# Attention residual on ScalarE and VectorE instead of GpSimd, with another order of row tiles in an eight-core sandwich block

### What does this kernel compute?

```python
def _layernorm(x):                       # eps 1e-5, no gain, no offset
    return (x - mean(x)) / sqrt(var(x) + eps)

def attn(a):                             # parameter tokens: K (4096x1024), V (4096x1024)
    g = gelu(a @ K.T)                    # exact gelu
    w = g / norm(g, axis=-1) * sqrt(4096)
    return w @ V

def ffn(a):                              # a_prev: the row before it in its sequence, zero for the first
    xr = mu_r * a + (1 - mu_r) * a_prev
    xk = mu_k * a + (1 - mu_k) * a_prev
    return sigmoid(xr @ W_r.T) * (square(relu(xk @ W_k.T)) @ W_v.T)

x = x + _layernorm(attn(_layernorm(x)))  # x: 4 x 8192 x 1024, f32
x = x + _layernorm(ffn(_layernorm(x)))
```

### What was edited?

`TILES` puts a second chunk of four tiles ahead of the short ones, and `HALO` and `HV` move one chunk later. In the first chunk the values begin with tiles 2 and 3, and the wait for all GELUs stands ahead of tile 0. The residual leaves GpSimd: ScalarE now writes x - mean * r from the loaded x into `yb`, and VectorE adds a * r from PSUM (`attn_sum`). The PSUM pair is therefore released by VectorE (`s_x1`) instead of ScalarE (`s_yat`). `ln2_rows(0, 0)` moves from ahead of the second chunk's first GELU to behind its third, some later rows move by a few key blocks, and the input loads of chunk 1 wait for K block 5 instead of the first pieces of K.

```diff
--- before.py
+++ after.py
@@ -21,9 +21,9 @@
 
 
 
-TILES = [4, 3, 3, 3, 3, 4, 4, 4, 4]
-HALO = 1
-HV = 4
+TILES = [4, 4, 3, 3, 3, 3, 4, 4, 4]
+HALO = 2
+HV = 5
 NCH = len(TILES)
 FIRST = [sum(TILES[:c]) for c in range(NCH)]
 N1 = [n + (c == HALO) for c, n in enumerate(TILES)]
@@ -282,7 +282,7 @@
                                        in_=ln2d[128 - LPAD + 512 * c:128 + 512 * (c + 1), :]
                                        ).then_inc(s_lnT[c % 2], 16)
 
-            sp.wait_ge(s_k0[3], 16)
+            sp.wait_ge(s_k[5], 16)
             for i in range(2):
                 load_xa(1, i)
             for i in range(2, N1[1]):
@@ -408,12 +408,6 @@
                 pool.dma_start(out=V_sb[:, j * 4096:(j + 1) * 4096],
                                in_=vv[j * 128:(j + 1) * 128, :]).then_inc(s_v[j], 16)
 
-            def residual(n):
-                pool.wait_ge(s_xr[n % 2], 16 * (n // 2 + 1))
-                pool.wait_ge(s_yat, n + 1)
-                pool.tensor_tensor(out=yb[n % 2], in0=yb[n % 2], in1=xr[n % 2], op=ALU.add
-                                   ).then_inc(s_x1, 1)
-
 
             roots = 0
 
@@ -463,7 +457,6 @@
             for c in range(NCH):
                 if c == 1:
                     attn_root(0, 2)
-                    residual(2)
                     ln2_root(0, 1)
                 if c > 0:
                     attn_root(c - 1, TILES[c - 1] - 1)
@@ -471,10 +464,8 @@
                         ln2_root(0, 2)
                     if c == HV + 1:
                         attn_root(HV, TILES[HV])
-                    residual(BASE[c - 1] + TILES[c - 1] - 1)
                     ln2_root(c - 1, TILES[c - 1] - 1)
                     if c == HV + 1:
-                        residual(BASE[c] - 1)
                         ln2_root(HV, TILES[HV])
                 if c == NCH - 1:
                     load_weights()
@@ -482,9 +473,7 @@
                     for i in range(N1[1]):
                         ln1_root(1, i)
                     attn_root(0, 0)
-                    residual(0)
                     attn_root(0, 1)
-                    residual(1)
                     ln2_root(0, 0)
                     continue
                 for w in range(TILES[c]):
@@ -493,10 +482,8 @@
                     for i in ln1_during(c, w):
                         ln1_root(c + 1, i)
                     if w >= 1:
-                        residual(BASE[c] + w - 1)
                         ln2_root(c, w - 1)
             attn_root(NCH - 1, NT[-1] - 1)
-            residual(NTALL - 1)
             ln2_root(NCH - 1, NT[-1] - 1)
             for u in range(32):
                 out_root(u)
@@ -582,9 +569,9 @@
                 for s in keys:
                     if s == 28 and w == 0 and c > 0:
                         square_sums(c)
-                    if c == 0 and w == 0 and s % 4 == 0:
+                    if c == 0 and w == (2 if s < 24 else 0) and s % 4 == 0:
                         pe.wait_ge(s_v[s // 4], 16)
-                    if w == 0:
+                    if w == (2 if c == 0 else 0):
                         pe.wait_ge(s_gel, c * NSB + s + 1)
                     for h in range(2):
                         i = pe.matmul(bank[:, h * 512:(h + 1) * 512],
@@ -604,15 +591,17 @@
                     pe.wait_ge(s_l1T[0], 16 * ln1T_upto(B1[c] + N1[c] - 1, 0))
                     pe.wait_ge(s_l1T[1], 16 * ln1T_upto(B1[c] + N1[c] - 1, 1))
                 if c == 1:
-                    pe.wait_ge(s_yat, 2)
+                    pe.wait_ge(s_x1, 2)
                 for s in range(NSB):
                     scores(c, s)
                 if c == 0:
-                    pe.wait_ge(s_gel, NSB)
+
 
 
                     for j in range(6):
-                        for w in (0, 2, 3):
+                        for w in (2, 3, 0):
+                            if j == 0 and w == 0:
+                                pe.wait_ge(s_gel, NSB)
                             values(0, w, range(4 * j, 4 * j + 4))
                         if j == 0:
                             square_sums(0)
@@ -625,7 +614,7 @@
                         values(0, w, range(24, NSB))
                     continue
                 for w in range(NT[c]):
-                    pe.wait_ge(s_yat, BASE[c] + w - 1)
+                    pe.wait_ge(s_x1, BASE[c] + w - 1)
                     if w < TILES[c]:
                         values(c, w, range(NSB))
                     else:
@@ -648,7 +637,7 @@
                 if c == 0:
                     for h in range(2):
                         pe.wait_ge(s_w["r"][h], 16)
-                    pe.wait_ge(s_yat, NTALL)
+                    pe.wait_ge(s_x1, NTALL)
                 pe.wait_ge(s_mix, 16 * c + 16)
                 for t in range(4):
                     u = 4 * c + t
@@ -717,8 +706,9 @@
                     if stores_upto(n - 2, n % 2):
                         act.wait_ge(s_x1st[n % 2], 16 * stores_upto(n - 2, n % 2))
                     act.wait_ge(s_n2, n - 1)
-                act.activation(out=yb[n % 2], in_=attn_bank(n), func=AF.Identity,
-                               bias=st[:, 21:22], scale=st[:, 20:21]).then_inc(s_yat, 1)
+                act.wait_ge(s_xr[n % 2], 16 * (n // 2 + 1))
+                act.activation(out=yb[n % 2], in_=xr[n % 2], func=AF.Identity,
+                               bias=st[:, 21:22]).then_inc(s_yat, 1)
 
             def ln2_rows(c, t):
                 n = BASE[c] + t
@@ -746,17 +736,19 @@
                     act.activation(out=gT[:, s * 512:s * 512 + COLS[c]],
                                    in_=ps_s[use % 3][:, 0:COLS[c]], func=AF.Gelu
                                    ).then_inc(s_gel, 1)
-                    if c == 1 and s == 3:
+                    if c == 1 and s == 2:
+                        ln2_rows(0, 0)
+                    if c == 1 and s == 4:
                         attn_rows(0, 2)
-                    if c == 1 and s == 6:
+                    if c == 1 and s == 7:
                         ln2_rows(0, 1)
-                    if c > 0 and s == (7 if c == 1 else 4):
+                    if c > 0 and s == (9 if c == 1 else 4):
                         attn_rows(c - 1, TILES[c - 1] - 1)
-                    if c == 1 and s == 10:
+                    if c == 1 and s == 14:
                         ln2_rows(0, 2)
                     if c == HV + 1 and s == 6:
                         attn_rows(HV, TILES[HV])
-                    if c > 0 and s == (20 if c == 1 else 13):
+                    if c > 0 and s == (24 if c == 1 else 13):
                         ln2_rows(c - 1, TILES[c - 1] - 1)
                     if c == HV + 1 and s == 18:
                         ln2_rows(HV, TILES[HV])
@@ -765,7 +757,6 @@
                         ln1_rows(1, i)
                     attn_rows(0, 0)
                     attn_rows(0, 1)
-                    ln2_rows(0, 0)
                     continue
                 for w in range(TILES[c]):
                     if w >= 1:
@@ -881,10 +872,18 @@
                 col = t if t < TILES[c] else 4
                 dve.wait_ge(p_o, n + 1)
                 if n >= 2:
-                    dve.wait_ge(s_yat, n - 1)
+                    dve.wait_ge(s_x1, n - 1)
                 moments(st, attn_bank(n))
                 dve.tensor_scalar(out=st[:, 14:15], in0=st[:, 13:14], scalar1=l2e[:, col:col + 1],
                                   scalar2=None, op0=ALU.add).then_inc(s_vp, 1)
+
+
+            def attn_sum(c, t):
+                n = BASE[c] + t
+                dve.wait_ge(s_yat, n + 1)
+                dve.scalar_tensor_tensor(out=yb[n % 2], in0=attn_bank(n),
+                                         scalar=stp[n % 2][:, 20:21], in1=yb[n % 2],
+                                         op0=ALU.mult, op1=ALU.add).then_inc(s_x1, 1)
 
             def ln2_stats(c, t):
                 n = BASE[c] + t
@@ -1034,8 +1033,6 @@
                     ln2_stats(0, 1)
                 if c > 0:
                     attn_stats(c - 1, TILES[c - 1] - 1)
-                if c == 1:
-                    ln2_stats(0, 2)
                 if c == HV + 1:
                     attn_stats(HV, TILES[HV])
                 square(c, 0)
@@ -1043,9 +1040,14 @@
                     square(c, s)
                     if s >= 2:
                         add(c, s - 1)
-                    if c > 0 and s == 6:
+                    if c == 1 and s == 4:
+                        attn_sum(0, 2)
+                        ln2_stats(0, 2)
+                    if c > 0 and s == (12 if c == 1 else 6):
+                        attn_sum(c - 1, TILES[c - 1] - 1)
                         ln2_stats(c - 1, TILES[c - 1] - 1)
                     if c == HV + 1 and s == 10:
+                        attn_sum(HV, TILES[HV])
                         ln2_stats(HV, TILES[HV])
                 add(c, NSB - 1)
                 hi_lo(c)
@@ -1055,6 +1057,8 @@
                         ln1_stats(1, i)
                     attn_stats(0, 0)
                     attn_stats(0, 1)
```

(4 more changed lines are left out.)

### What does the profiler show before the change?

One profiled execution on the slowest core, in us unless ns is written; L12 is line 12 of the kernel. 1 busy time (PEld: TensorE's weight loads), 2 busy tenths in 40 slices (PEclk: granted clock), 3 DMA queues, 4 the chain that ended last, 5 costly groups with the idle time before them and its releaser, 6 DMA issues.

```text
span 1260.7 us, 18822 instructions; the slowest of 8 cores (1254.0 to 1260.7 us)
## 1 busy us (share of the span) xinstructions
PE 1233.5 (98%) x5990; PEld 583.4 (46%) x5990; DVE 793.9 (63%) x1354; ACT 418.1 (33%) x581; POOL 320.0 (25%) x358
## 2 busy tenths in 40 slices
PE   4999999999999999999999999999999999999997
PEld 2444554554645544444444444444444444444443
DVE  4661597784875867843863674387448566766634
ACT  2321431422423324322422332241144344434442
POOL 4000403213123033022103102211325333443343
PEclk9999999999999999999999999999999999999999
DMA  9999413313224041244123303324964444344231
GB/s 173 197 171 154 138 64 84 117 31 104 68 58 135 10 109 59 84 102 126 42 50 101 109 9 101 92 77 70 205 167 145 132 123 135 119 133 121 99 134 67
DMA packets 95729, 132.86 MB, mean 105 GB/s; under 512 B 67584, under 2 KB 67584, under 8 KB 92944
## 3 DMA queue, kind: packets, MB, share of 16 engines
q1 hardware_dynamic: 91888, 108.32, 29.9%
q0 software_dynamic: 3600, 23.07, 11.1%
q10 hardware_dynamic: 144, 0.26, 0.1%
HBM read 96.48 MB, written 42.21 MB: 110 GB/s over the span
## 4 chain that ended last, share of the span: by engine, by line
PE 97%; POOL 1%; issue 1%; DMA 1%; ACT 0%; DVE 0%; SPq 0%; POOLq 0%; DVEq 0%; ACTq 0%
PE ps_s L543 36%; PE ps_o L590 32%; PE ps_k L644 9%; PE ps_r L659 9%; PE ps_v L684 8%; PE ps_e L590 2%; DMA xr<-xin 1%; PE ps_v L674 0%; POOL yb L414 0%; PE ps_o L520 0%; ACT yb L720 0%; POOL K_sb L398 0%; ACT gT L746 0%; ACT ln1b L694 0%; POOL stp L423 0%
## 5 line engine op out<-in xcount | busy, mean ns | idle before, releaser
L543 PE MATMUL ps_s<-ln1T,K_sb 128*128 128x512 bf16 (+2 forms) x2304 | 454.7, 361 | 2.9 <-ACT gT L746 1.8
L590 PE MATMUL ps_o<-V_sb,gT 128*128 128x512 bf16 x1920 | 418.1, 379 | 0.0
L543 PEld LDWEIGHTS ps_s<-ln1T,K_sb 128*128 128x128 bf16 x2304 | 227.7, 99 | 228.7 <-issue 24.1
L590 PEld LDWEIGHTS ps_o<-V_sb,gT 128*128 128x128 bf16 x1920 | 187.2, 98 | 224.3
L746 ACT ACTIVATE gT<-ps_s 128x512 bf16<-128x512 f32 (+2 forms) x288 | 157.7, 549 | 280.1 <-PE ps_s L543 279.9
L913 DVE TENSOR_TENSOR tmp<-gT 128x512 f32<-128x512 bf16 (+2 forms) x279 | 190.0, 681 | 79.3 <-ACT gT L746 65.1
L921 DVE TENSOR_TENSOR acc<-acc,tmp 128x512 f32<-128x512 f32 (+2 forms) x279 | 176.6, 633 | 0.9
L423 POOL TENSOR_TENSOR st<-st,half 128x1 f32<-128x1 f32 x62 | 44.9, 725 | 427.5 <-DVE st L875 333.9
L659 PE MATMUL ps_r<-Wr_sb,xrT 128*128 128x512 bf16 x512 | 115.7, 379 | 0.0
L684 PE MATMUL ps_v<-Wv_sb,kaT 128*128 128x512 bf16 x496 | 112.1, 379 | 0.0
L644 PE MATMUL ps_k<-xkT,Wk_sb 128*128 128x512 bf16 x512 | 111.8, 379 | 0.0
(11 more groups left out here) (99 smaller groups left out, 723.1 us busy)
## 6 DMA issues: line engine op xcount, KB each, us to landing
xr<-xin SPq DMA_DIRECT2D x32, 512.0 KB, 5.2
x1s<-yb SPq DMA_DIRECT2D x32, 512.0 KB, 3.0
x1b<-x1s SPq DMA_DIRECT2D x32, 512.0 KB, 3.3
out<-x1b SPq DMA_DIRECT2D x31, 512.0 KB, 2.7
xa<-xin SPq DMA_DIRECT2D x27, 512.0 KB, 6.0
ln2d<-ln2b SPq DMA_DIRECT2D x33, 256.0 KB, 2.3
V_sb<-vv POOLq DMA_DIRECT2D x8, 1024.0 KB, 79.3
K_sb<-kT POOLq DMA_DIRECT2D x7, 1024.0 KB, 36.0
```

Of the source, the lines that this page charges most:

```text
L543: i = pe.matmul(ps_s[use % 3][:, 0:COLS[c]], K_sb[:, o + d * 128:o + d * 128 + 128], ln1T[:, d * 512:d * 512 + COLS[c]], start=(d == 0), s ...
L590: i = pe.matmul(bank[:, h * 512:(h + 1) * 512], gT[:, s * 512 + o:s * 512 + o + 128], V_sb[:, s * D + h * 512:s * D + (h + 1) * 512], star ...
```

### How fast was the old version?

| what | value |
|---|---|
| time, median of 3 | 1260.85 us |
| the profiled execution: time, span of its slowest core (core 7) | 1261.95 us, 1260.7 us |
| spans of the eight cores | 1254.0 to 1260.7 us |
| mean granted TensorE clock, cores 0 to 3 and 4 to 7 | 0.994 to 0.998, 0.992 |
| TensorE busy | 1233.5 us (98%) |
| VectorE, ScalarE, GpSimd busy | 793.9, 418.1, 320.0 us (63%, 33%, 25%) |
| share of TensorE in the chain that ended last | 97% |
| first score matmul of core 7 | 20.35 us |

### What did the forecast say?

TensorE, busy 98% of the span, was taken to bound the kernel, so only its waits could be won: 1.1 + 1.8 = 2.9 us, 1260.85 - 2.9 = 1257.95 us. Forecast 1257.9 us, range 1254.5 to 1261.0.

### Did it help?

New time over old: 0.9938, so faster.

The changed kernel takes 1252.39 us (median of 4 runs, 1251.85 to 1254.49), against 1260.85 us before, so by the medians 8.5 us less; the ratio is 0.9938, 95% interval 0.9918 to 0.9957. Runs in which one die stayed at a much lower clock (one of the kernel before beside this result, 1481.37 us, and ten beside the experiments) are left out of all times.

What follows compares the result with a forecast made beforehand.

Steps and rivals of the forecast that it cites:

- three waits of TensorE that would go: First chunk's values (1.1 us) and two places where a score matmul waits for a GELU (1.8 us): all go, 2.9 us.
- the rest of the change: 78 us taken from GpSimd and 40 us put on VectorE: worth nothing by themselves, as both engines have idle time.
- this term, sized at 1.2 us: Start of chunk 2, core 7: the ln2 row comes earlier through a quicker VectorE addition, removing a 1.20 us wait.
- the later input loads would stay hidden: Input loads of chunk 1, issued later: should stay hidden behind other work; no gain or loss counted.
- The wait of 1.1 us ahead of the first values: First chunk's values wait for the last GELU: 1.1 us goes, since tiles 2 and 3 need no ring bank.
- The wait of 0.6 us at the start of chunk 1: Start of chunk 1: the score matmul's wait goes because the ln2 row moves behind the third GELU; 0.6 us.
- VectorE's later release of a PSUM pair: End of a tile's values: release about 1.3 us later than ScalarE's row, mostly fitting, least surely in short chunks.
- the way to about 1265 us that the forecast feared: Short-chunk tiles: VectorE's late sum makes TensorE wait a microsecond or so for the bank; any slower result had chance 0.11.
- the forecast had 2.3 us of these 4.1: Start of chunk 2: the ln2 row comes earlier by about 1.15 us for each of two tiles on the way.

### Why was the prediction wrong?

The forecast added up three waits of TensorE that would go, 1.1 us at the first chunk's values and 0.6 and 1.2 us at the starts of chunks 1 and 2, and put the rest of the change at nothing. It had the direction right, 2.9 us instead of the measured 8.5, and its range began 2.1 us above the measured 1252.39 us.

- **The main cause.** About half of the gain is one place, the start of the chunk behind the halo chunk (the chunk that carries the extra row; before, this is the start of chunk 2). ScalarE works in order, and the ln2 row (the second layernorm) of the last tile but one stood ahead of the next chunk's first GELU; on core 0 TensorE filled its three PSUM banks, waited 2.56 us, and then ran at a granted clock of 0.50 (1.2 GHz) from about 227 to 230 us of the trace. That stage took 46.0 us before and 41.6 us after. With that one row moved behind the third GELU and nothing else changed, the kernel took 1255.1 us instead of 1259.4 us: 4.4 us less, and the clock stayed at 1.00.
- **The step that failed: this term, sized at 1.2 us, with nothing for the clock behind the wait.** It was taken from core 7, the slowest core of the profiled execution. Cores 4 to 7 ran 7.5 to 7.7 us of the chunk ahead at a granted clock of 0.81; TensorE came later to the boundary there, found a wait of 1.2 us and kept its clock. Cores 0 to 3 had no such stretch in that chunk and waited 2.6 us, and on three of them the clock then fell to 0.50, which cost 1.8 us more; on core 1 it did not fall. The time is that of the slowest core, so one core whose clock falls is enough for it. The slowest core's trace hid the cost that the other executions have. The missing part is 4.4 - 1.2 = 3.2 us.
- **The second step that failed: that the later input loads would stay hidden and be worth nothing.** They are worth 2.3 us (1257.2 us with that line alone against 1259.5 us). Loaded early, 2 MB of x go beside the first blocks of K; the large K loads then land 33 to 37 us after their issue instead of 28 to 31 us, and TensorE waits for K: 2.1 us in three pieces on one core where the early loads were put back into the changed kernel. On core 7 before, slowed to 0.81, no wait for K was left to see. Part of the gain is given back in the profiled execution of the changed kernel, where six of eight cores wait 0.3 to 1.2 us for V in the first values; with the same loads and the old residual the traces of the experiments show no such wait, or 0.4 us on one core. What makes that difference was not tried.
- **What was right.** The wait of 1.1 us ahead of the first values went by starting with tiles that need no ring bank. The wait of 0.6 us at the start of chunk 1 went too. VectorE's later release of a PSUM pair cost nothing: no wait for a bank is in the trace, so the way to about 1265 us that the forecast feared did not come true.
- **What the residual's move is worth.** Nothing by itself that these runs can tell. It shortens the chain from attention row to ln2 row (at the boundary of the main cause the row begins 0.8 us behind the first score matmul instead of 4.9 us; the forecast had 2.3 us of these 4.1) and so removes the same waits: alone it gave 1254.4 us against 1259.5 us, 5.1 us for the 4.4 + 0.6 us of the two waits. But with the additions left on GpSimd, four edits that only take away waits gave 1251.0 us, and the new chunk order with the new first values and the later loads gave 1251.2 us. Both take the row or the boundary out of the way by other means.
- **The sum with its sizes mended:** 1.1 + 0.6 + 4.4 + 2.3 = 8.4 us. The kernel in which just these four are taken away was 8.4 us faster (1251.0 against 1259.4 us). That the whole change measured 8.5 us is in part luck: it was measured beside 1260.85 us, 1.4 us above the kernel before of the experiments, and the changed kernel pays the waits for V.
- **A theory that fell on the way.** The stretches at 0.81, which cost core 7 about 5 us in the first chunk's scores, looked like the explanation. They came back in the profiled executions of none of six other kernels, three of which load as the kernel before does, and the kernel before itself ran at mean clocks of 0.996 to 0.999 in sixteen later runs, where core 7 had 0.992. So no edit of the change decides them, as far as these runs tell. Nor do they belong to the kernel before alone: in one run of the changed kernel (1254.49 us, not traced) cores 2 and 3 had 0.997 and spans of 1252.7 and 1253.3 us, the other six 1248.6 to 1250.6 us, which may be the same. What starts them is left open.

### What carries over to other kernels?

An instruction of an in-order engine that waits for a long chain should not stand ahead of the work that feeds the bounding engine; moving one such row back by three items of the ring cost nothing here and gave 4.4 us, against 5.1 us for taking 78 us of additions off another engine. Price a short wait of TensorE by the length of the whole stage against its undisturbed sisters (46.0 against 41.6 us), not by the wait alone, because the clock behind it may fall. And read a boundary on several cores: the slowest core of a profile can be slow for a reason of its own that hides the wait that others pay.

### What did the hardware show that was not expected?

- A wait of TensorE of 2.56 us on core 0 was followed by a granted clock of 0.50 until about 230 us of the trace, which cost 1.8 us more (46.0 - 41.6 - 2.6). With the load line alone changed, the same followed on all eight cores. But a wait of 2.58 us at the same place on core 1 of the first execution was followed by none (1.00 from 226 to 230 us; the stage took 44.3 us), nor was one of 1.20 us on core 7 (1.00 to about 238 us). So the length of the wait alone does not decide it; what does was not shown.
- There is a granted clock between the two levels: stretches of 5 to 15 us at 0.81 on cores 2 to 7, with all eight cores in dense matmuls nearly throughout. The Trainium skill, "TensorE: Matmul & The Clock Gate", section "Seeing it yourself", tells of a peak-current limit that takes a whole die to 13/16 of the clock once a third core works, and holds while the load lasts. The level agrees (0.81); the rest does not in this execution: the stretches end under the same load, and on the first die cores 0 and 1 stayed at 1.00 while cores 2 and 3 were at 0.81. Core 0, then core 3, the same five microseconds:

```profile
35.00:40.00 5.00, 5.00 (x25) 1.00 0.99 191
...
35.00:40.00 5.00, 5.00 (x21) 0.81 1.01 195
```
